# Early-fusion block: landmark columns copied at register offsets, an earlier setup, and unread TensorE passes

**Profiler page.** The page is one execution under the profiler, slowest core; times in us unless marked ns, Lnnn a source line. Parts: engine busy times, 40 slices in busy tenths (PEclk is TensorE's granted clock), DMA queues, the critical chain, the costliest instruction groups (busy, mean ns, idle before and its releaser), DMA issues.

```text
span 1719.3 us, 34891 instructions
## 1 busy us (share of the span) xinstructions
PE 1623.6 (94%) x11116; PEld 1583.4 (92%) x11116; DVE 1334.1 (78%) x4362; ACT 834.5 (49%) x1680; POOL 443.3 (26%) x534
## 2 busy tenths in 40 slices
PE   1599999999999999998599999999999999999997
PEld 1499999999999999998599999999999999999996
DVE  2478888888889888897678888888888877667673
ACT  1476677676677776666233333333333333333331
POOL 1344444444454544443210110101101101011010
PEclk9999999999999999999699999999999999999998
DMA  4211222211222211201200102101111011011110
GB/s 118 79 55 53 70 69 67 73 52 55 69 69 72 69 48 59 88 27 58 67 28 30 57 30 64 56 28 56 51 37 56 28 56 59 28 56 39 46 38 21
DMA packets 73659, 93.67 MB, mean 54 GB/s; under 512 B 32318, under 2 KB 51712, under 8 KB 73568
## 3 DMA queue, kind: packets, MB, share of 16 engines
q1 hardware_dynamic: 71616, 91.05, 17.8%
q10 hardware_dynamic: 1952, 1.66, 0.4%
HBM read 53.30 MB, written 39.39 MB: 54 GB/s over the span
## 4 chain that ended last, share of the span: by engine, by line
PE 49%; DVE 1%; ACT 0%; DMA 0%; issue 0%; SPq 0%; DVEq 0%
PE bank L406 37%; PE bank L1573 3%; PE bank L1526 3%; PE bank L1514 2%; PE bank L1546 2%; PE bank L1559 1%; PE bank L1592 1%; DMA b_pq<-pq_spill 0%; DVE b_o L1698 0%; DVE b_zt L1742 0%; ACT b_xn L1647 0%; DVE b_nr L1694 0%; DVE b_zg L1810 0%; DVE b_st L1756 0%; ACT b_zt L1611 0%
## 5 line engine op out<-in xcount | busy, mean ns | idle before, releaser
L406 PE MATMUL bank<-w,b_hid 128*128 128x284 f32 x2304 | 324.1, 297 | 0.0
L406 PE MATMUL bank<-b_xt,w 128*128 128x384 f32 x1536 | 317.6, 342 | 0.0
L406 PEld LDWEIGHTS bank<-w,b_hid 128*128 128x128 f32 x2304 | 309.1, 189 | 0.0
L406 PEld LDWEIGHTS bank<-b_xt,w 128*128 128x128 f32 x1536 | 268.1, 189 | 0.0
L1638 ACT ACTIVATE b_hid<-bank 128x384 fp32r<-128x384 f32 x256 | 125.8, 492 | 259.6 <-PE bank L1573 259.6
L1679 POOL TENSOR_TENSOR b_h<-b_h,bo 128x768 f32<-128x768 f32 x32 | 59.2, 1850 | 611.3 <-DVE b_ot L1726 611.3
L1716 DVE SCALAR_TENSOR_TENSOR b_hid<-bank,b_hid 128x384 fp32r<-128x384 f32 x256 | 142.2, 556 | 28.8 <-ACT b_hid L1638 27.4
L662 PE MATMUL bank<-a_ew,a_ek 128*128 128x256 f32 x512 | 118.6, 385 | 15.3 <-ACT a_ek L785 15.3
L662 PEld LDWEIGHTS bank<-a_ew,a_ek 128*128 128x128 f32 x512 | 96.6, 193 | 28.4 <-ACT a_ek L785 16.0
L1066 DVE TENSOR_SCALAR a_ck<-bank,a_ln 128x384 f32<-128x384 f32 (+1 forms) x128 | 79.0, 623 | 53.0 <-PE bank L732 53.0
L925 POOL TENSOR_TENSOR a_ll<-a_kt,a_bd 128x128 fp32r<-128x128 f32 x128 | 107.7, 872 | 36.2 <-DVE a_kt L1038 36.2
(11 more groups left out here) (214 smaller groups left out, 3828.3 us busy)
## 6 DMA issues: line engine op xcount, KB each, us to landing
a_x<-in_x SPq DMA_DIRECT2D x64, 256.0 KB, 4.0
h_spill<-a_h SPq DMA_DIRECT2D x32, 384.0 KB, 4.3
pq_spill<-a_pq SPq DMA_DIRECT2D x32, 384.0 KB, 4.2
b_pq<-pq_spill SPq DMA_DIRECT2D x32, 384.0 KB, 3.5
b_h<-h_spill SPq DMA_DIRECT2D x32, 384.0 KB, 3.9
out<-b_out SPq DMA_DIRECT2D x32, 384.0 KB, 2.5
a_h<-in_txt SPq DMA_DIRECT2D x32, 128.0 KB, 2.1
a_pk<-in_w SPq DMA_DIRECT2D x1, 568.0 KB, 3.8
```

The lines of the kernel that those rows point to most:

```text
L406: mm = pe.matmul(out, a, b, start=start and n == 0, stop=stop and n == len(passes) - 1)
```

**Old kernel.**

| what | before |
|---|---|
| median of 3 runs | 1722.96 us (1721.34 to 1723.96) |
| profiled execution, own time | 1721.18 us |
| its span in the trace | 1719.3 us |
| TensorE busy (products) | 1623.6 us, 94% |
| VectorE busy | 1334.1 us, 78% |
| ScalarE busy | 834.5 us, 49% |
| GpSimd busy | 443.3 us, 26% |
| granted clock, 0 to 60 us / 60 to 90 / 820 to 860 / 1680 to 1719 | 1.00 / 0.94 / 0.66 / 0.88 |
| TensorE busy in those stretches | 8.7 of 60 us / 25.4 of 30 / 21.4 of 40 / 27.8 of 39 |

**Reference program.**

```python
q, k, v = proj(Wq), proj(Wk), proj(Wv)              # token mixing over x, 256 tokens
ew, ek = jnp.exp(w_bias * local_mask), jnp.exp(k)
y = sigmoid(q) * einsum('ts,nsd->ntd', ew, ek * v) / einsum('ts,nsd->ntd', ew, ek)
h = layernorm(y @ out_w + out_b + _flatten(x)) * ln_g + ln_b
h = concatenate([h, txt], axis=1)
...
K = layernorm(h) @ Wk.T + bk                        # Q and V likewise, 16 heads of 16
landmarks = K[:, :, landmark_idx, :]
Phi_Q, Phi_K = exp(-_sq_dists(Q, landmarks) / temperature), exp(-_sq_dists(K, landmarks) / temperature)
W_kernel = exp(-C_K[:, :, landmark_idx, :] / temperature) + REG * eye(64)
Y = solve(W_kernel, Phi_K^T V); out = Phi_Q Y / norm
h = h + out @ Wo.T + bo
h = h + ffn(layernorm(h))                           # two layers, 256 -> 1024 -> 256, with a mixture of LoRA experts
```

**Modification.** With 16 slots the gather products and their one-hot matrix are gone. The setup computes the landmark rows' numbers instead; VectorE loads them into 16 registers, and in each turn copies 16 columns of the transposed rows, high and low halves of both tiles in one instruction, from those offsets to columns 384 to 399. The key projection waits for these copies. The copies of the turned kernels (PN) move from VectorE to ScalarE, ahead of its copy of xt. The part of h that reads only the input is issued before z instead of before h. VectorE's split of x moves ahead of the query clamps. In the setup the small loads move to ScalarE's queue, the first x is loaded there, the value bias is loaded and scaled later, and ScalarE's conversions are reordered. The second stage's weights are loaded from turn 1 on and converted from turn 2 on. Unread 128x128 by 128x256 products are issued on TensorE in the first turns of both stages and between them.

```diff
         def _(sy):
-            for dst, src in loads:
-                sy.dma_start(dst, src).then_inc(loaded, 16)
             for dst, src in token_loads:
                 sy.dma_start(dst, src).then_inc(token_weights, 16)
+            for half in (slice(0, C), slice(C, P)):
+                sy.dma_start(a["x"][half, 0, :, :].rearrange("p l h -> p (l h)"),
+                             ins["x"][0:1].rearrange("n c l -> c (n l)")).then_inc(t.semaphore("a_x_loaded0"), 16)
 
         @block.scalar
         def _(act):
+            for dst, src in loads:
+                act.dma_start(dst, src).then_inc(loaded, 16)
             for dst, src in weights_loads:
                 act.dma_start(dst, src).then_inc(weights, 16)
-            act.wait_ge(weights, 16 * len(weights_loads))
-            for n in "qkv":
-                act.activation(a["attn_w" + n][:, 0, :, :], a["attn_wf" + n][:, :, :], ACT.Copy).then_inc(wa_high, 1)
             act.wait_ge(token_weights, 16 * len(token_loads))
             act.wait_ge(token_zeroed, 4)
...
                 act.activation(a["wq_hi"][:, u, u * C:(u + 1) * C], a["tok_whole"][:, 2 * C:3 * C], ACT.Copy)
             act.activation(a["res"][:, :, :], a["res_whole"][:, :, :], ACT.Copy)
+            act.wait_ge(weights, 16 * len(weights_loads))
+            for n in "qkv":
+                act.activation(a["attn_w" + n][:, 0, :, :], a["attn_wf" + n][:, :, :], ACT.Copy).then_inc(wa_high, 1)
...
+            if slots != SMALL:
+                link(ve.memset(t.gather[:, :, :], 0.0))
             ve.wait_ge(loaded, 16 * len(loads))
...
-            for c in range(NT):
-                link(ve.tensor_copy(t.gather[:, c, 0:slots], t.banks[1][:, c * slots:(c + 1) * slots]))
+            if slots == SMALL:
+                link(ve.tensor_copy(t.rows[:, :], t.banks[1][0:1, 0:slots]))
+            else:
+                for c in range(NT):
+                    link(ve.tensor_copy(t.gather[:, c, 0:slots], t.banks[1][:, c * slots:(c + 1) * slots]))
...
-            for c in range(NT):
-                mm = pe.matmul(t.banks[1][:, c * slots:(c + 1) * slots], hot[:, c * P:(c + 1) * P],
-                               pick[:, 0:slots], start=True, stop=True, skip_group_check=True)
+            if slots == SMALL:
+                mm = pe.matmul(t.banks[1][0:1, 0:slots], token[:, :], pick[:, 0:slots], start=True, stop=True)
+            else:
+                for c in range(NT):
+                    mm = pe.matmul(t.banks[1][:, c * slots:(c + 1) * slots], hot[:, c * P:(c + 1) * P],
+                                   pick[:, 0:slots], start=True, stop=True, skip_group_check=True)
             mm.then_inc(product, 1)
...
         ring = Ring(order, free, t.banks, own=own, shared=range(5))
+        FILL_PASSES, LAST_PASSES = {("kv", 0): (4,), ("den", 0): (0, 2), ("h", 0): (7, 7)}, 7
+        H_AHEAD = ("z", 0) if slots == SMALL else ("h", 0)
...
+        xl_made = Signal(sem("xl_made"), slots)
+        XW = T if slots == SMALL else TL
...
+        def take_turned(eng):
+            def step(x):
+                for i in range(NT * TB):
+                    eng.wait_ge(ready["t"].sem, ready["t"].upto(x, i))
+                    if x.follows(1):
+                        eng.wait_ge(ready["z"].sem, ready["z"].upto(x, back=1))
+                    dst, src = PN[:, i // TB, i % TB * TW:(i % TB + 1) * TW], ring.bank("t", i)[:, 0:TW]
+                    copy = eng.activation(dst, src, ACT.Copy) if slots == SMALL else eng.tensor_copy(dst, src)
+                    copy.then_inc(free["t"].sem, 1)
+            return step
...
         @block.sync
         def _(sy):
             def load_x(x):
+                if isinstance(x.s, int) and x.s == 0:
+                    return
...
+
+            def load_value_bias(x):
+                if isinstance(x.s, int) and x.s == 0:
+                    for h in range(HA):
+                        sy.dma_start(BVZ[h % hpc * slots:(h % hpc + 1) * slots, h // hpc, 0:DA],
+                                     ins["bv"][:, h * DA:(h + 1) * DA].broadcast_to([slots, DA])).then_inc(bvz_loaded, 16)
...
             if solver:
-                pipeline(sy, [(3, load_txt), (7, store_z), (0, load_x), (0, load_weights), (4, store_h), (6, store_w),
+                pipeline(sy, [(3, load_txt), (7, store_z), (0, load_x), (1, load_weights), (1, load_value_bias), (4, store_h), (6, store_w),
...
+            def h_input(x):
+                ring.wait(pe, "h", 0, x)
+                for tc in range(2):
+                    pe.matmul(ring.bank("h")[:, tc * M:(tc + 1) * M], XO[:, x.par, 0, tc * P:(tc + 1) * P], ob[:, :],
+                              start=(tc == 0), stop=False, skip_group_check=True)
+                    for hh in range(HT):
+                        own = slice(tc * M + hh // 2 * P, tc * M + (hh // 2 + 1) * P)
+                        pe.matmul(ring.bank("h")[:, own], XS[:, x.par, hh, tc * P:(tc + 1) * P], res[:, hh % 2, :],
+                                  start=False, stop=False, skip_group_check=True)
+
             def h(i):
                 def step(x):
-                    ring.wait(pe, "h", i, x)
-                    for tc in range(2):
-                        pe.matmul(ring.bank("h")[:, tc * M:(tc + 1) * M], XO[:, x.par, 0, tc * P:(tc + 1) * P], ob[:, :],
-                                  start=(tc == 0), stop=False, skip_group_check=True)
-                        for hh in range(HT):
-                            own = slice(tc * M + hh // 2 * P, tc * M + (hh // 2 + 1) * P)
-                            pe.matmul(ring.bank("h")[:, own], XS[:, x.par, hh, tc * P:(tc + 1) * P], res[:, hh % 2, :],
-                                      start=False, stop=False, skip_group_check=True)
                     pe.wait_ge(free["num"].sem, free["num"].upto(x))
...
                     for c in range(NT):
-                        pe.transpose(o[:, c * P:(c + 1) * P], XN[:, x.par, c, i * P:(i + 1) * P], t.ident[:, :])
-                    for c in range(NT):
+                        mm = pe.transpose(o[:, c * P:(c + 1) * P], XN[:, x.par, c, i * P:(i + 1) * P], t.ident[:, :])
+                    for c in range(NT if slots != SMALL else 0):
                         mm = pe.matmul(o[:, T:T + P], XN[:, x.par, c, i * P:(i + 1) * P], t.gather[:, c, :],
                                        start=(c == 0), stop=(c == NT - 1), skip_group_check=True)
                     mm.then_inc(ready["xt"].sem, 1)
@@ -701,7 +735,10 @@
                 w, width = (wa["k"], TL) if stage == "ak" else (wa["q"], T)
...
                 def step(x):
-                    pe.wait_ge(free["xt"].sem, free["xt"].upto(x))
+                    if stage == "ak" and slots == SMALL:
+                        pe.wait_ge(xl_made.sem, xl_made.upto(x))
+                    else:
+                        pe.wait_ge(free["xt"].sem, free["xt"].upto(x))
...
-            pipeline(pe, [(skew, step_of[stage](i)) for stage, i, skew in order], peel=8)
+            def idle_passes(number, bank):
+                for _ in range(number):
+                    pe.matmul(t.banks[bank][:, 0:L], t.ident[:, :], ew[:, 0, :], start=True, stop=True,
+                              skip_group_check=True)
+
+            def beside_first(stage, i):
+                passes = FILL_PASSES.get((stage, i), ())
+
+                def step(x):
+                    if slots == SMALL and isinstance(x.s, int) and x.s < len(passes):
+                        idle_passes(passes[x.s], 4)
+                    step_of[stage](i)(x)
+                return step
+
+            stages = [(skew, beside_first(stage, i)) for stage, i, skew in order]
+            stages.insert(next(n for n, job in enumerate(order) if job[:2] == H_AHEAD), (2, h_input))
+            pipeline(pe, stages, peel=8)
+            if slots == SMALL:
+                idle_passes(LAST_PASSES, 0)
...
-                    act.activation(XT[:, 0, i, :], ring.bank("xt", i)[:, 0:TL], ACT.Copy).then_inc(xt_high.sem, 1)
+                    act.activation(XT[:, 0, i, 0:XW], ring.bank("xt", i)[:, 0:XW], ACT.Copy).then_inc(xt_high.sem, 1)
...
             def high_weights(x):
                 if isinstance(x.s, int) and x.s < 2:
+                    if x.s == 1:
+                        act.wait_ge(b_low, FIRST)
...
             if CH == 2:
-                pipeline(act, [(2, exp_k), (2, exp_q), (5, kernels_k), (4, norm2), (3, norm1), (4, take_xt),
-                               (5, kernels_q), (4, take("ak")), (4, take("aq")), (0, split_x), (4, take_v), (0, high_weights)],
+                pipeline(act, [(2, exp_k), (2, exp_q), (5, kernels_k), (4, norm2), (3, norm1), (5, take_turned(act)), (4, take_xt),
+                               (5, kernels_q), (4, take("ak")), (4, take("aq")), (4, take_v), (0, split_x), (2, high_weights)],
...
                       (4, low_square("aq", 0, 1))]
-            pipeline(po, stages + ([(0, low_weights)] if solver else []), peel=8)
```

(66 more changed lines are left out.)

**Predicted.** The prediction took TensorE to bound the first stage's steady turn. From 1723 us it took 20 for the start, added 4 given back, took 3 between the stages and added 8 for longer turns: 1712 us, range 1678 to 1742.

**Effect.** Change in run time: -2.5%.

| what | before | after |
|---|---|---|
| median of the timed runs | 1722.26 us (1721.34 to 1723.96) | 1678.87 us (1677.83 to 1679.75) |
| ratio to before, 95% interval | | 0.9747 (0.973 to 0.9764) |
| span in the trace | 1719.3 us | 1676.0 us |
| TensorE busy / VectorE / ScalarE / GpSimd | 1623.6 / 1334.1 / 834.5 / 443.3 us | 1595.6 / 1350.8 / 852.7 / 406.4 us |

The kernel became 43.4 us faster, where 10.3 had been forecast. TensorE lost 28.0 us of busy time although unread passes were added to its work, VectorE gained 16.6, and GpSimd lost 36.9 although none of its work was taken out.

A forecast was written before the change was run, and what follows sets the result against it.

The forecast's parts named there:

- The bound: First stage's steady turn: TensorE bounds its 23.5 us; six gather products go, at most 1.34 us a turn, 43 over 32 turns.
- The failed step: First stage's steady turn: a longer chain makes it 0.1 to 0.8 us longer, over 30 turns +3 to +24, likeliest +8.
- that chain: Key projection to the end of GpSimd's landmark tile: 8.9 us, then the first distance product, with 0.5 us to spare.
- 0.5 to spare: Between the end of GpSimd's landmark tile (314.17) and the first distance product (314.76): 0.5 us of slack.
- The delay before the key projection: Low halves end about 304.35, sixteen column copies take 1.4 to 2.1 us, projection starts at 305.9 to 306.5 instead of 305.25.
- The allowance for the register: VectorE's column copies: 0.09 to 0.13 us each with a register to resolve, where comparable operations take 0.086.
- The start: First turns: early first x and later weight conversions shorten waits of 5.04 and 14.16 us; gain 20 us, less 4.
- The term given back: First turns: 4 us of the start's 20 are lost again when the weight conversions run in a busier turn.
- Between the stages: Passage from first to second stage: unread passes hold the clock, where 40 us showed 0.66 of it; gain perhaps 3 us.

**Why the prediction was wrong.**

The main cause of the outcome: in the first stage TensorE's own order of work sets a turn, and 1.34 us of gather products left it each turn, with hardly a wait taking their place. The mean turn went from 23.50 to 22.17 us, 35.3 of the 43.4 us saved. With unread products of the same shape put back, and nothing else, the turn was 23.31 us and the kernel took 1714.7 us instead of 1678.9.

- **The bound.** The prediction said that TensorE bounds the steady turn of 23.5 us and that the six gather products are 1.34 us of it, 43 us in all as an upper bound. Right: two groups of 0.67 us each were measured when they were put back.
- **The failed step.** It then said that a chain takes the gain away and makes a turn 0.1 to 0.8 us longer: the key projection 0.65 to 1.25 us later than before, and from there 8.9 us through GpSimd's landmark tile, with 0.5 us to spare. It took these 8.9 us as fixed, and after the change they were 7.08. The 8.9 us held 1.82 in which GpSimd stood: the tile took 3.53 us because VectorE's split of x, 2.04 us, began beside it. The change moves that split to a time when VectorE had idled 1.9 us for the query distances, and the tile took 1.71. With the split alone put back the tile took 3.53 us again, one of its four operations 2287 ns against 466, key projection to first distance product took 9.49 us instead of 8.27, and the kernel took 1715.8 us. The turn was then 23.61 us, 0.11 longer than before the change, which lies in the forecast's 0.1 to 0.8, but by other sizes: the projection came 0.11 us later and not 0.65 to 1.25, and nothing was to spare where 0.5 had been counted. That the two errors nearly cancel is luck; that a chain would bind with the split in its old place was right. The diff showed the move; the sum had no term for it.
- **What that chain was really made of.** With the split put back TensorE waited 1.07 us, and last of all not for the tile but for the low half of the queries on VectorE, which frees its bank and which the split delays as well. The prediction followed one of two chains that run side by side, and not the one that ends last: in the kernel before, the tile ended 0.59 us ahead of the first distance product, which the prediction read as 0.5 to spare, and the low half of the queries only 0.15 us ahead:

```profile
314.00 0.61 DVE L1038 SCALAR_TENSOR_TENSOR a_qt<-bank,a_attn_bq,a_qt 128x384 fp32r<-128x384 f32 x1
```

- **The delay before the key projection.** Forecast 4.0 to 4.6 us from the first transposes to the projection, measured 3.47 (before: 3.36). The low halves ended at 2.14 us, not 2.5, and sixteen column copies took 1.24 us, one every 0.07 us, not every 0.09 to 0.13. The allowance for the register was not needed. The concern itself was sound. With the copies doubled the turn grew by 1.12 us and the kernel took 1715.2 us; with the input part of h back in its old place TensorE idled 1.05 us before the projection and the kernel took 1710.7 us. So the gain needs three things at once, TensorE without the gather products, the early split and the input part of h ahead of z: with any one of them undone the kernel loses 32 to 37 us of the 43. The move of the turned kernels' copies to ScalarE was not undone alone, and its share isn't shown.
- **The start.** Forecast 20 us less 4 given back; measured 22.6 us ahead at the first denominator product and 4.9 at turn 4. The wait of 14.16 us for the exponentials was read rightly, but taken as if it were worth its length. The term given back was not 4 but 17.8 us. The conversions moved into turns in which VectorE works: with the weights back at turn 0 the first such product came 15.8 us later and turn 4 only 4.6, and the kernel took 1682.8 us, so 11.2 of the 17.8 us belong to this move. The other 6.6 went with the rest of the earlier start, 6.9 us ahead at the first product and 0.25 at turn 4 when the weights' move is undone; what takes them back was not tried.
- **Between the stages.** Forecast 3 us, measured 2.8. So the size was right, but for the most part not by the cause that was named: with all unread passes taken out the passage was 0.6 us longer, not 3, and 3.4 us were lost in the first turns, where the forecast had no term for the passes. What else shortens the passage stays open.

The two misses have opposite signs: 8 us lost against 35 gained in the steady turns, 16 against 4.9 at the start. The largest missing term is the split's move, by which the chain from the key projection to the tile's end got 1.8 us shorter instead of keeping its length.

The Trainium skill, in SBUF — State Buffer, section "Who interferes with whom", says that a VectorE instruction with two SBUF inputs contends with a GpSimd instruction that reads SBUF, that the port pair they share is an exclusive lock, and that the order of issue decides which of the two blocks. This trace agrees in both directions: one GpSimd operation went from 466 to 2287 ns beside the split (2.06 us, both inputs in SBUF), and a VectorE operation of 0.16 us lasted 2.73 beside a GpSimd conversion of 2.88.

**What to carry to other kernels.**

When work leaves the engine that sets the pace, follow every chain that meets it, and do not copy the length of a chain from the old trace before asking which of its operations were stretched by a neighbour that the change moves: compare the same operation in another stretch, as the landmark tile, which in the kernel before took 1.69 to 1.72 us in its last three turns, where no split of x runs. A wait at the start of a pipeline is worth only what the next turns don't give back; date it by a marker several turns later. And in an in-order engine a removed piece of work pays only if something else stands ready to be done while its replacement is made elsewhere.

The row that would have told it stood in the kernel before:

```profile
818.62 1.72 POOL L925 TENSOR_TENSOR a_ll<-a_kt,a_bd 128x128 fp32r<-128x128 f32 x4 [1.14 <-DVE a_kt L1038]
```

**What the runs showed of the hardware.**

- A VectorE operation on two SBUF operands and a GpSimd operation did not slow each other a little: in the two pairs shown, the one that came second stood until about the other's end. 1.82 us were added to a single GpSimd operation of 0.47 us, and 2.57 to a VectorE operation of 0.16.
- Sixteen VectorE copies of 128x4 elements from register offsets took 1.24 us, 0.07 us from one start to the next with each lasting 0.16; sixteen more took another 1.14.
- Unread passes raised the granted clock between the stages from 0.78 to 0.96, took 10.7 us of TensorE's time there, and changed the length of that stretch little (38.66 us with them, 39.27 without). In the first turns without them the granted clock was 0.50 from 50 to 60 us, with them 0.83, and there they were worth 3.4 us.
- A short wait can stand in the weight load's row alone: at the key projection that row reports 0.31 us for the columns and the product's row nothing, while z to the key projection took 1.71 us against 1.52 where the columns were ready in time.
